# Cross-attention and feed-forward block: another order of loads, casts and products in the head

## What was changed

x's first two tiles come in two transfers, one on each of two queues, and ahead of ctx. The key and query weights come in the first 256 columns and the next 256. PE's fill is 10 products of 128 columns instead of 3 of 512; its list then goes: transposes of x, keys 0, queries 0, keys 1, queries 1, scores 0, a value piece, keys 2, a value piece. Batch 0's queries are all made by `first_q` in float32, so its transposed x is no longer split. The casts of wk and wv go from ACT to GpSimd, the split of wq's halves to turns 2 and 8 of GpSimd. DVE and ACT orders follow.

```diff
@@ -77,7 +77,7 @@
         ident = sb("ident", [P, P])
-        ones = sb("ones", [P, 512])
+        ones = sb("ones", [P, P])
         xn = sb("xn", [P, NT, D])
...
@@ -149,6 +149,8 @@
+        first, second = slice(0, 2 * P), slice(2 * P, HALF)
+
         def cols(b, n):
...
@@ -218,10 +220,11 @@
             xt = x.rearrange("(t p) d -> p t d", p=P)
-            sp.dma_start(x_sb[:, 0:TT, :], xt[:, 0:TT, :]).then_inc(ld_x0, 16)
-            sp.dma_start(wk_sb[:, lower], Wk[:, lower]).then_inc(ld_wk[0], 16)
-            sp.dma_start(wq_sb[:, lower], Wq[:, lower]).then_inc(ld_wq[0], 16)
+            sp.dma_start(x_sb[:, 0, :], xt[:, 0, :]).then_inc(ld_x0[0], 16)
+            sp.dma_start(wk_sb[:, first], Wk[:, first]).then_inc(ld_wk_first, 16)
+            sp.dma_start(wk_sb[:, second], Wk[:, second]).then_inc(ld_wk[0], 16)
             sp.dma_start(wv_sb[:, lower], Wv[:, lower]).then_inc(ld_wv[0], 16)
+            sp.dma_start(wq_sb[:, second], Wq[:, second]).then_inc(ld_wq[0], 16)
             sp.dma_start(wv_sb[:, upper], Wv[:, upper]).then_inc(ld_wv[1], 16)
...
@@ -313,7 +316,8 @@
                 pool.wait_ge(ld_rows, 4 * 16)
-                pool.wait_ge(ld_x0, 16)
+                pool.wait_ge(ld_x0[0], 16)
+                pool.wait_ge(ld_x0[1], 16)
                 pool.wait_ge(ld_x1, 16)
...
@@ -353,9 +357,15 @@
             low_half(ctx_lo[:, 0:NK], ctx_sb[:, 0:NK], ctx_hi[0:C, 0:NK], ctx_hi_made, ctx_lo_made)
+            pool.wait_ge(ld_wv[0], 16)
+            nc.gpsimd.tensor_copy(wv_hi[0:C, lower], wv_sb[:, lower]).then_inc(wv_hi_made, 1)
+            low_half(wv_lo[:, lower], wv_sb[:, lower], wv_hi[0:C, lower], wv_hi_made, wv_lo_made)
+            pool.wait_ge(ld_wk_first, 16)
+            pool.wait_ge(ld_wk[0], 16)
+            nc.gpsimd.tensor_copy(wk_hi[0:C, lower], wk_sb[:, lower]).then_inc(wk_hi_made, 1)
             low_half(wk_lo[:, lower], wk_sb[:, lower], wk_hi[0:C, lower], wk_hi_made, wk_lo_made)
-            low_half(wv_lo[:, lower], wv_sb[:, lower], wv_hi[0:C, lower], wv_hi_made, wv_lo_made)
-            low_half(wq_lo[:, lower], wq_sb[:, lower], wq_hi[:, lower], wq_hi_made, wq_lo_made)
+            pool.wait_ge(ld_wk[1], 16)
+            nc.gpsimd.tensor_copy(wk_hi[0:C, upper], wk_sb[:, upper]).then_inc(wk_rest_hi, 1)
             pool.wait_ge(ld_wv[1], 16)
...
@@ -371,8 +381,12 @@
                 if u == 2:
+                    pool.wait_ge(ld_wq_first, 16)
+                    pool.wait_ge(ld_wq[0], 16)
+                    split(wq_hi[:, lower], wq_lo[:, lower], wq_sb[:, lower], wq_made, 0)
+                if u == 8:
                     pool.wait_ge(ld_wq[1], 16)
-                    split(wq_hi[:, upper], wq_lo[:, upper], wq_sb[:, upper], wq_rest, 0)
+                    split(wq_hi[:, upper], wq_lo[:, upper], wq_sb[:, upper], wq_made, 2)
                 if u == 3:
...
@@ -425,7 +439,9 @@
         def _(act):
+            act.dma_start(x_sb[:, 1, :], x[P:2 * P, :]).then_inc(ld_x0[1], 16)
             act.dma_start(ctx_sb[:, 0:NK], ctxT[:, 0:NK]).then_inc(ld_ctx0, 16)
+            act.dma_start(wq_sb[:, first], Wq[:, first]).then_inc(ld_wq_first, 16)
...
@@ -482,21 +498,16 @@
             high_half(ctx_hi[0:C, 0:NK], ctx_sb[:, 0:NK], ld_ctx0, ctx_hi_made)
-            high_half(wk_hi[0:C, lower], wk_sb[:, lower], ld_wk[0], wk_hi_made)
+            keep_xT()
             keep_k_hi(0)
-            high_half(wv_hi[0:C, lower], wv_sb[:, lower], ld_wv[0], wv_hi_made)
-            keep_xT()
-            keep_xT_hi(0)
             keep_q_hi(0, ptr_hi)
...
             keep_q_hi(1, pv_bank)
-            high_half(wq_hi[:, lower], wq_sb[:, lower], ld_wq[0], wq_hi_made)
-            high_half(wk_hi[0:C, upper], wk_sb[:, upper], ld_wk[1], wk_rest_hi)
             exp_tile(0, 0)
             exp_tile(0, 1)
+            keep_values(0, 0, 0, ptr_hi)
+            keep_values(1, 0, 1, ptr_lo)
             exp_tile(0, 2)
-            keep_values(0, 0, 0, ptr_lo)
-            keep_values(1, 0, 1)
             exp_tile(0, 3)
...
@@ -584,7 +595,7 @@
                 lo, hi = g * TT, g * TT + TT
-                dve.wait_ge(xT_hi_made, g + 1)
+                dve.wait_ge(xT_hi_made, g)
                 low_half(xnT_lo[:, lo * P:hi * P], xT_bank(g)[:, 0:(hi - lo) * P], xnT_hi[:, lo * P:hi * P], xT_lo_made)
...
@@ -647,21 +658,21 @@
             nc.vector.memset(ones[:, :], 1.0).then_inc(ones_made, 1)
-            dve.wait_ge(ld_x0, 16)
+            dve.wait_ge(ld_x0[0], 16)
+            dve.wait_ge(ld_x0[1], 16)
             stats1(0, TT)
...
             keep_k_lo(0)
-            keep_xT_lo(0)
             keep_q_lo(0, ptr_hi)
-            keep_k_lo(1, ptr_lo)
             row_max(0, 0)
             row_max(0, 1)
-            keep_q_lo(1, pv_bank)
+            keep_k_lo(1, ptr_lo)
             row_max(0, 2)
...
             first_norm(1)
+            keep_q_lo(1, pv_bank)
             row_rden(0, 2)
...
@@ -885,35 +896,33 @@
             pe.wait_ge(ones_made, 1)
-            for _ in range(3):
-                nc.tensor.matmul(score_bank[3][:, :], ones[:, 0:P], ones[:, :], start=True, stop=True)
-            pe.wait_ge(ld_ctx0, 16)
-            pe.wait_ge(ld_wk[0], 16)
-            first_k(0, proj_bank)
+            for _ in range(10):
+                nc.tensor.matmul(score_bank[3][:, 0:P], ones[:, :], ones[:, :], start=True, stop=True)
             pe.wait_ge(consts_made, 4)
             transpose_x(0)
-            first_k(1, ptr_lo)
-            pe.wait_ge(ld_wq[0], 16)
+            pe.wait_ge(ld_ctx0, 16)
+            pe.wait_ge(ld_wk_first, 16)
+            first_k(0, proj_bank)
+            pe.wait_ge(ld_wq_first, 16)
             pe.wait_ge(xT_kept, 1)
             first_q(0, ptr_hi)
-            pe.wait_ge(xT_lo_made, 1)
+            first_k(1, ptr_lo)
             first_q(1, pv_bank)
...
             pe.wait_ge(ctx_lo_made, 1)
+            pe.wait_ge(wv_lo_made, 1)
+            value_piece(0, 0, 0, ptr_hi)
             pe.wait_ge(wk_lo_made, 1)
             project_k(2)
-            pe.wait_ge(wv_lo_made, 1)
             pe.wait_ge(k_lo_made, 2)
-            value_piece(0, 0, 0, ptr_lo)
-            pe.wait_ge(q_lo_made, 2)
-            value_piece(0, 0, 1, pv_bank)
+            value_piece(0, 0, 1, ptr_lo)
...
-                    pe.wait_ge(v_kept, 1)
+                    pe.wait_ge(v_kept, 2)
                 else:
...
@@ -928,7 +937,7 @@
                 if u - 1 in XT_SLOTS:
-                    pe.wait_ge(xT_lo_made, XT_SLOTS[u - 1] + 1)
+                    pe.wait_ge(xT_lo_made, XT_SLOTS[u - 1])
                 if fb >= 0 and p - 1 in OUT_SLOTS:
...
@@ -955,15 +964,18 @@
                         pe.wait_ge(lo_kept, 2)
-                        pe.wait_ge(wq_lo_made, 1)
+                        pe.wait_ge(ld_wq[0], 16)
                     else:
...
                     if u + 2 == 4:
-                        pe.wait_ge(wq_rest, 2)
+                        pe.wait_ge(ld_wq[1], 16)
+                    if u + 2 in (PAIRS, PAIRS + 4):
+
+                        pe.wait_ge(wq_made, 2 if u + 2 == PAIRS else 4)
                     if (u + 2) % PAIRS == 0:
-                        pe.wait_ge(xT_lo_made, (u + 2) // PAIRS + 1)
-                    project_q(u + 2, q_bank(u + 2))
+                        pe.wait_ge(xT_lo_made, (u + 2) // PAIRS)
+                    (first_q if u + 2 < PAIRS else project_q)(u + 2, q_bank(u + 2))
                 if has_rows(u):
...
```

More of the change, by code:

```diff
@@ L107, in xattn_ffn_kernel @@
         tail_hid_bank = ((score_bank[2], score_bank[3]), (pv_bank, proj_bank))
-        ld_x0, ld_x1 = sem("ld_x0"), sem("ld_x1")
+        ld_x0, ld_x1 = [sem(f"ld_x0_{t}") for t in range(2)], sem("ld_x1")
+        ld_wk_first, ld_wq_first = sem("ld_wk_first"), sem("ld_wq_first")
         ld_wq, ld_wk, ld_wv = ([sem(f"{w}{h}") for h in range(2)] for w in ("ld_wq", "ld_wk", "ld_wv"))
@@ L118, in xattn_ffn_kernel @@
         wk_hi_made, wk_lo_made = sem("wk_hi_made"), sem("wk_lo_made")
-        wq_hi_made, wq_lo_made = sem("wq_hi_made"), sem("wq_lo_made")
         wv_hi_made, wv_lo_made = sem("wv_hi_made"), sem("wv_lo_made")
         wv_rest_hi, wk_rest_hi = sem("wv_rest_hi"), sem("wk_rest_hi")
-        wv_rest, wk_rest, wq_rest = sem("wv_rest"), sem("wk_rest"), sem("wq_rest")
+        wv_rest, wk_rest, wq_made = sem("wv_rest"), sem("wk_rest"), sem("wq_made")
         xT_kept, first_normed = sem("xT_kept"), sem("first_normed")
```

## What the kernel has to compute

```python
def _L0_xattn_ref(x, context, Wq, Wk, Wv, Wo, bo):     # called with _layernorm(x), 16 heads of 64
    q = x @ Wq ; k = context @ Wk ; v = context @ Wv   # x (4,256,128), context (4,512,96), inner 1024
    ...                                                # reshaped to heads
    sim = jnp.einsum('bhid,bhjd->bhij', q, k) * SCALE
    attn = jax.nn.softmax(sim, axis=-1)
    out = jnp.einsum('bhij,bhjd->bhid', attn, v)
    return out @ Wo + bo
x = x + _L0_xattn_ref(_layernorm(x, axis=-1), ctx_768, ...)
x = x + _L0_ffn_ref(_layernorm(x, axis=-1), ...)       # relu(t @ w1 + b1) @ w2 + b2 of expert 0, then a layer norm
```

## The kernel as it stood

| | |
|---|---|
| time, median of 3 runs | 249.14 us (248.67 to 249.38) |
| profiled execution's own time | 249.06 us |
| its span | 247.3 us |
| PE busy | 238.2 us (96%) |
| DVE busy | 186.9 us (76%) |
| ACT busy | 193.1 us (78%) |
| POOL busy | 182.8 us (74%) |

### Its profile

One profiled execution on the slowest core, in us unless ns is written; L12 is line 12 of the kernel. 1 busy time (PEld: TensorE's weight loads), 2 busy tenths in 40 slices (PEclk: granted clock), 3 DMA queues, 4 the chain that ended last, 5 costly groups with the idle time before them and its releaser, 6 DMA issues.

```text
span 247.3 us, 6521 instructions
## 1 busy us (share of the span) xinstructions
PE 238.2 (96%) x2506; PEld 177.6 (72%) x2506; DVE 186.9 (76%) x471; ACT 193.1 (78%) x481; POOL 182.8 (74%) x226
## 2 busy tenths in 40 slices
PE   7889999999999999999999999999999999999983
PEld 2365777777777787777777877777777877778872
DVE  1598788888888868677888669787788678866545
ACT  3789988888999668988799668998699668986521
POOL 1858899999969677988589675955588774945863
PEclk9999999999999999999999999999999999999999
DMA  6970100040000010000002000000000000000000
GB/s 163 269 205 3 24 3 0 3 97 3 0 3 3 12 25 0 3 0 3 0 3 48 8 3 3 3 0 3 0 3 4 21 3 1 1 3 3 3 21 21
DMA packets 6142, 5.98 MB, mean 24 GB/s; under 512 B 640, under 2 KB 4736, under 8 KB 6112
## 3 DMA queue, kind: packets, MB, share of 16 engines
q1 hardware_dynamic: 5440, 4.26, 6.7%
q0 software_dynamic: 560, 1.11, 2.1%
q10 hardware_dynamic: 112, 0.20, 0.4%
HBM read 3.93 MB, written 0.52 MB: 18 GB/s over the span
## 4 chain that ended last, share of the span: by engine, by line
PE 88%; DVE 5%; DMA 2%; POOL 2%; ACT 1%; issue 1%; POOLq 0%; DVEq 0%
PE pv_bank L851 23%; PE score_bank L821 17%; PE ptr_lo L838 12%; PE score_bank L859 4%; PE score_bank L755 4%; PE proj_bank L804 2%; PE pv_bank L797 2%; PE proj_bank L793 2%; PE proj_bank L792 2%; PE pv_bank L798 2%; DMA x_sb<-in_x 2%; PE ptr_hi L838 2%; PE score_bank L874 2%; DVE negmax L602 1%; PE score_bank L882 1%; PE score_bank L756 1%
## 5 line engine op out<-in xcount | busy, mean ns | idle before, releaser
L303 POOL TENSOR_TENSOR probs<-probs,rden 128x512 f32<-128x512 f32 x125 | 127.7, 1042 | 45.4 <-DVE rden L607 41.7
L458 ACT ACTIVATE probs<-score_bank,negmax 128x512 f32<-128x512 f32 x128 | 88.0, 688 | 9.7 <-DVE negmax L602 5.0
L602 DVE TENSOR_REDUCE negmax<-score_bank 128x1 f32<-128x512 f32 x128 | 84.5, 681 | 6.1 <-PE score_bank L821 5.9
L851 PE MATMUL pv_bank<-probsT,values 128*64 128x256 f32 x496 | 60.3, 385 | 0.0
L464 ACT ACTIVATE probsT<-ptr_lo 128x512 f32<-128x512 f32 x63 | 37.4, 594 | 23.8 <-PE ptr_lo L838 23.3
L617 DVE COPY probsT<-ptr_hi 128x512 f32<-128x512 f32 x63 | 43.0, 682 | 15.8 <-PE ptr_hi L838 15.8
L838 PEld LDWEIGHTS ptr_lo<-ident,probs 64*128 64x128 f32 x504 | 38.2, 139 | 16.8 <-issue 12.5
L851 PEld LDWEIGHTS pv_bank<-probsT,values 128*64 128x64 f32 x496 | 32.9, 136 | 15.5
L838 PE MATMUL ptr_lo<-ident,probs 64*128 64x64 f32 x504 | 42.8, 225 | 1.2 <-ACT values L454 0.6
L838 PE MATMUL ptr_hi<-ident,probs 64*128 64x64 f32 x504 | 43.0, 225 | 0.0
L838 PEld LDWEIGHTS ptr_hi<-ident,probs 64*128 64x128 f32 x504 | 38.2, 139 | 0.5
(11 more groups left out here) (181 smaller groups left out, 381.1 us busy)
## 6 DMA issues: line engine op xcount, KB each, us to landing
ctx_sb<-in_ctxT SPq DMA_DIRECT2D x1, 576.0 KB, 8.7
wq_sb<-in_Wq SPq DMA_DIRECT2D x2, 256.0 KB, 5.6
wo_sb<-in_Wo SPq DMA_DIRECT2D x1, 512.0 KB, 9.1
w_sb<-in_w SPq DMA_DIRECT2D x2, 256.0 KB, 7.7
wk_sb<-in_Wk SPq DMA_DIRECT2D x2, 192.0 KB, 5.5
wv_sb<-in_Wv SPq DMA_DIRECT2D x2, 192.0 KB, 5.9
x_sb<-in_x SPq DMA_DIRECT2D x1, 384.0 KB, 7.2
ctx_hi<-ctx_hi POOLq DMA_DIRECT2D x3, 128.0 KB, 2.6
```

The lines of the kernel that those rows point to most:

```text
L303: nc.gpsimd.tensor_tensor(probs[:, u % 2, i, :], probs[:, u % 2, i, :], rden[:, u % 2, i:i + 1].to_broadcast([P, NK]), ALU.mult).then_inc( ...
L458: nc.scalar.activation(probs[:, u % 2, i, :], score_bank[i][:, :], ACT.Exp, bias=negmax[:, u % 2, i:i + 1], accum_out=den[:, u % 2, i:i + ...
L602: nc.vector.tensor_reduce(negmax[:, u % 2, i:i + 1], score_bank[i][:, :], AX_X, ALU.max, negate=True).then_inc(maxed, 1)
L851: ins = nc.tensor.matmul(pv_bank[cols(h, DH), 0:NQ], values[:, kt, c:c + DH], probsT[:, u % 2, h, kt, :], start=(kt == 0), stop=(kt == KT ...
```

## On the chip

New time over old: 1.0029, so close to no change.

The changed kernel takes 249.68 us (median of 19 runs, 248.99 to 251.4) against 249.04 us for the kernel before (19 runs, 248.61 to 249.66): a ratio of 1.0029, 95% interval 1.0017 to 1.0041. It is slower by 0.64 us in the medians. Its profiled execution took 249.28 us, 0.40 us under its own median, with a span of 247.5 us.

What follows compares the result with a forecast made beforehand. With PE at nine tenths or more over most of the kernel, only when it becomes continuous and its work then could move the end. Terms -0.6 +0.4 +0.3, less 0.1 for the fill, gave 249.1 us, range 247.9 to 250.3.

Steps and rivals of the forecast that it cites:

- the sum: Whole kernel: -0.6 +0.4 +0.3 = +0.1 us, less 0.1 for the shorter fill, giving 249.1 us, no measurable change.
- The load of x in two halves: Head of the kernel: two halves on two queues, ahead of everything else, land 0.6 us sooner, 0.2 to 1.0 open.
- The first key product behind the transposes: Before the first scores: 0.86 us now comes ahead of them, 0.4 us net; scores start about 0.2 us earlier.
- the casts taken from ScalarE: Head: they ran before the first exponential, so free nothing on the chain; GpSimd should finish them before its first norm.
- A float32 query product: PE's query products: one costs 0.45 us; against the three products it replaces, no difference is taken.
- The low half of unit 1's keys (k_lo): DVE, nearly full: 0.69 us of work now follows the first two row maxima; 0.3 us taken as reaching PE.
- the shorter fill: PE's fill at the start: being shorter, it takes 0.1 us off the total.
- The way to the other side: Fill to first products: fill ends early, PE falls to the slow pace, first products double: 251.0 us; slower given 0.24.

## Review

### Why the prediction was wrong

It forecast 249.1 us and no measurable change; 249.68 us and 1.0029 were measured. The time lies in the range given, but the kernel did get slower, clear of the noise (interval 1.0017 to 1.0041). That the time came out near the forecast is luck: the gain in the head was put 1.3 us too low, and a loss of 0.9 us was not in the sum.

- The load of x in two halves was to land 0.6 us sooner. It landed 2.7 us sooner (the statistics started at 2.96 instead of 5.63 us). The direction was right, the size far off: the halves took 2.0 and 2.1 us from issue to landing, the one transfer 4.9. Whether the reason is the prediction's, half the packets on each queue, was not tried.
- The first key product behind the transposes was to cost 0.4 us net, so that the scores start 0.2 us earlier. It cost 1.2: from the normalised x to the scores 4.58 us went by instead of 3.38. The key product waited 0.3 us for ctx and took 1.49 us instead of 1.10. The scores still started 1.5 us earlier, at 9.35 instead of 10.82.
- The step that failed: the reordered lists of ScalarE and GpSimd have no term in the sum. The prediction says of them only that the casts taken from ScalarE free nothing on the chain and that "GpSimd should have the casts done before its first norm is due". They were done by then, but that was not what needed them first. The change also puts unit 0's third exponential behind the second value piece in ScalarE's list; that piece stands behind keys 2 in PE's list, and keys 2 wait for the low half of wk, the fifth of GpSimd's operations in a row. So the exponential started at 14.22 us, where its maximum was ready at about 12.8 and where it had started at 14.08 in the kernel before. The lead of 1.5 us was gone. With this exponential alone moved ahead of the value pieces, the kernel took 248.74 us against 248.99 for the kernel before, 0.9 us less than the changed kernel by the medians against their own runs of before. The casts are the smaller part of it: PE waited about 0.2 us for them in the changed kernel's trace and 0.4 us in two traces with a later ctx, and with the casts given back to ScalarE the exponential came 0.56 us earlier against ctx.
- With that the chain begins with ctx and no longer with x. No term of the sum had ctx in it, and it is now issued 0.44 us later. In the two kernels with this chain unaltered, ctx landed 1.11 us apart, and the copy of unit 0's attention out of PSUM followed 20.68 and 20.69 us behind the start of ctx's cast. So a delay of this load reaches the end of unit 0 in full.
- A float32 query product was taken to cost the same as three fp32r ones. It costs about 0.07 us more (0.63 instead of 0.56 us) on an engine that never pauses there. With the float32 queries alone the kernel before took 249.26 instead of 248.99 us, ratio 1.0013 (1.0003 to 1.0022), and the trace shows 0.36 us more lag by unit 5, as in the changed kernel, of which this trace has lost a part by its end (+0.10 us there).
- The low half of unit 1's keys (k_lo), made behind the first two row maxima, was to cost 0.3 us. In the changed kernel it cost nothing: the maximum behind it was ready 1.4 us before its exponential started. It is on the chain once that exponential is moved forward: ScalarE then waits 0.34 us for this maximum.
- The 0.1 us for the shorter fill has no row behind it, and the runs show none: the transposes of x started 0.75 us behind the start of its normalisation in both kernels.
- The prediction has PE at nine tenths or more from the third slice of the page before to the last but one; the row has it from the fourth to the last but two. Nothing in the sum rests on it.
- The way to the other side, that the clock falls back between fill and first products, did not happen in the changed kernel's profile, where PE paused for 0.3 us only. With the old loads under the new order it did, if later than the prediction had it: 2.35 us without a product, about 1.5 us of work at 1.00, then a granted clock of 0.50 from 9.6 to 13 us, in a run of 252.06 us.

The main cause: the changed kernel is slower because its early x is spent in front of one exponential, which ScalarE's new order puts behind a value piece that comes late from PE, in part because PE waits for GpSimd's casts (0.9 us, shown by moving the exponential alone), and because the float32 queries add about 0.3 us (shown by making them alone: 0.27 us in the medians, 0.36 us of lag). The two traces differ by 0.22 us at the last units, which is -0.17 at unit 0 and +0.4 from the queries. The medians differ by 0.64 us. The rest is put down to the landing of ctx. In the five profiles that have the new loads its cast started at 5.95, 6.09, 6.54, 6.86 and 7.20 us, and in the same order these executions took 0.72 and 0.40 us less than their kernel's median and 0.03, 0.08 and 0.44 us more: the later ctx, the longer the run. The mean of the five starts is 6.53, 0.44 later than in the changed kernel's own profile, and 0.22 plus 0.44 is 0.66. That is worked out from five profiles and fits, but no run varied the landing on purpose.

Open is what makes single runs of the kernels with the new loads take about 251 us (three of the changed kernel's 19, three of the 40 of the four kernels built from it that keep these loads), which the kernel before did in none of its runs. Two of the changed kernel's three have a mean granted clock of 0.993 and one of 1.000, so the clock alone does not explain them. None of those runs left a trace.

### What to carry to other kernels

When a change makes one input early, look for the input that comes last now, here ctx, and follow each reordered list to what its first waiting entry waits for: an in-order engine passes a wait on to all that stands behind it, here an exponential that needed nothing of the value piece ahead of it. Work that nothing waits for yet goes behind work that the chain needs. Replacing several cheap products by one of nearly the same length is not free on the engine that never idles; its price is read from the steps between starts, not from busy times.

### What the runs showed of the hardware

- Two transfers of 64 KB, one on each of two queues and first on each, landed 2.0 and 2.1 us after their issue (2.0 to 2.3 in the five profiles that have them); one of 128 KB, first on its queue, landed after 4.9 us. The Trainium skill ("DMA: Bandwidth & Descriptors", Anatomy of one DMA) gives a transfer a constant part of about 2.0 us and the rest by its bytes, for the path from GpSimd, which these loads do not take; the halves agree with it, the 4.9 us do not. How much of the gain is the size and how much the second queue was not tried.
- What stands behind them took longer, and varied more. ctx, 192 KB, took 4.4 and 4.6 us from issue with the old loads and 4.8 to 6.0 us with the new ones, and 576 KB of it later in the queue 8.7 us in the kernel before against 10.7 us in the changed one.
- With the old loads under the new order the granted clock did not fall in PE's 2.35 us of idle but later: the transposes and first keys after it ran at 1.00, and the fall to 0.50 came about 1.5 us after PE had resumed work.
- At the very start the column for the granted clock reads 1.00, but the fill ran at half the later pace: twenty passes of 128 columns in 4.64 us, 0.23 us for each, as much as 256 columns take later (0.45 us for the two passes of a float32 query product in the kernel before). There the durations tell the pace, not the column.
